# One block for layer 1's join, norm, routing and projections; shared expert in the prelude; output by scatter-add

## The chip, the cores and the metric

The kernel runs on one core of a Trainium2 chip, in float32 throughout. The metric is the device time of one launch in microseconds (us). The kernel before takes 2527.27 us, the median of three runs (2525.1 to 2533.32).

## What is computed

Two layers over S = 4096 tokens of D = 256 elements. Cut to what matters:

```python
xn = layernorm(x)
# layer 0: a state-space mixer and a mixture of experts on the same xn
ssd    = mixer(xn)                      # 32 heads of 64, chunks of 64, inner width 2048
idx, w = gate(xn)                       # sigmoid scores of 16 experts in 4 groups;
                                        # best 2 groups, then best 4 experts of those 8
routed = sum_k w_k * (silu(xn @ w1_e.T) * (xn @ w3_e.T)) @ w2_e.T     # F = 128
shared = (silu(xn @ w1_s.T) * (xn @ w3_s.T)) @ w2_s.T                 # FS = 256, every token
x = x + (ssd @ W_out.T + b_out) + (routed + shared)
# layer 1
xn = layernorm(x)
q, k, v = (sigmoid(4 * (batchnorm_over_tokens(xn @ W.T) - 1)) for W in (Wq, Wk, Wv))
attn = (q * k * scale) @ (v.T @ v per head) @ Wp.T + bp               # 16 heads of 16
ffn  = sum over the best 2 of 8 experts of p_e * (silu(xn @ W1.T) * (xn @ W2.T)) @ W3.T   # F = 512
x = x + attn + ffn
```

The batch norm needs the statistics of all tokens before any q, k or v can be used.

## The kernel before, in words

Tokens are held as T = 32 tiles of 128, in NG = 8 groups of BIG = 4 tiles (GT = 512 tokens). Every stage is a block in which each engine has an instruction stream of its own, and the streams meet in semaphores. `pipeline(total, drain, body)` calls a body for steps 0 to total + drain - 1, and a body works on the group of this step and on those of earlier steps (`s.back(n)`). Blocks follow each other with a barrier. The order in a stream is the order of the code; nothing plans it. SP and ACT queue plain transfers, POOL queues the indirect ones. PE multiplies, DVE is the vector engine, ACT the scalar engine, POOL GpSimd.

The stages in order:

- **norm of layer 0** (`norm_phase`, L186 to L320): loads x, statistics and xn on DVE (L235, L258), xn stored to DRAM rows, PE transposes it (L301), multiplies it by the small weights (L309, scores of the router and the decay's dt), turns the result back (L317). ACT keeps the transposed rows (L284) and the projection (L290); DVE keeps `small` (L264). The PSUM tiles of all three are double.
- **routing of layer 0** (`route_phase`, L324 to L493, with `decay_work`, L505 to L617): scores, ranks by pairwise comparison (`ranks`, L411), counts of tokens per expert by PE, positions by scan (L463), weights, and beside it the decay tables of the mixer (POOL L524 to L535, DVE in the middle L543, then PE, ACT, SP).
- **SSD** (`ssd_phase`, L648 to L1137): the mixer, to DRAM as `ssd_out`, its sum of squares as `ss`; POOL scatters the rows of tokens to their slots by expert (L812).
- **experts of layer 0** (`expert_phase`, L1149 to L1336): 144 tiles of 128 rows sorted by expert. SP loads row tile n and the weights of all experts in one queue; PE transposes the rows (L1305), DVE copies them (L1274), PE multiplies up (L1316), ACT applies silu (L1258), DVE multiplies (L1280), PE multiplies down (L1333), DVE copies (L1287), POOL scatters the result to y rows (L1235), one spare place per token and choice.
- **weights of layer 1 and of the shared expert** (L1793 to L1807): one block of loads.
- **join** (`join_phase`, L1340 to L1467): the shared expert on PE (up L1447, down L1456) and, per token tile, POOL sums the four expert rows in three additions (L1382 to L1386), DVE scales `ssd_out`, adds x, bias, expert sum and shared expert (L1422 to L1431), and takes the row statistics (L1434).
- **norm and routing of layer 1**: the same functions, smaller.
- **attention** (`attn_phase`, L1471 to L1658): 48 units of projection (8 groups times 6 column blocks, 4 matmuls each, L1520), statistics from PSUM by DVE (L1602), kept by ACT (L1567); coefficients; then the v stage (L1577, L1590, L1541) and the output stage (L1556, L1655). POOL adds the bias bp to all of xs, then issues the 64 scatters of slots (L500) that the experts of layer 1 read.
- **experts of layer 1**: 72 tiles, rows gathered by POOL, a result scattered to y rows by choice. Each of the slots is in a DRAM buffer with a place of its own.
- **last join** (`last_phase`, L1662 to L1699): loads both expert rows of each token, adds them and xs, stores the output.

The row tiles of the first expert stage are ordered in SP's stream like this (from L1195):

```python
for n in range(e_n):
    if n:
        sp.wait_ge(s_w, 32 * n)
    load(sp, n, s_w)
    if 2 + n < XR:
        row_tile(2 + n)
for n in range(XR, nt):
    row_tile(n)
```

## Time and profile before

| | us |
|---|---|
| median of three runs | 2527.27 |
| lowest, highest | 2525.1, 2533.32 |
| the profiled execution | 2528.29 |
| its span | 2526.6 |
| PE busy, mean granted clock | 2167.9, 0.94 |
| DVE, POOL, ACT busy | 1612.1, 1402.4, 1168.7 |

The span is the time between the first and the last instruction of the profiled execution. Busy time of an engine is the sum of its instructions, waits left out. The stages have different limits, so the table says only that PE is idle for 359 us in all; where, the windows by stage tell.

### The profile page before, as it was taken

How to read it: one execution, taken by the hardware profiler on the slowest of the kernel's cores; microseconds unless marked ns; L12 is line 12 of the kernel's file. 1: busy time of each engine (PE TensorE's matmuls, PEld its weight loads, DVE VectorE, ACT ScalarE, POOL GpSimd, SP SyncE). 2: the span in 40 equal slices, each digit the busy share in tenths (PEclk: the TensorE clock that was granted, in tenths of full speed). 3: DMA queues.
4: the chain of work that ended last, by engine and by line, in shares of the span. 5: the costliest groups of instructions: out<-in, count | busy, mean ns of one | idle time of the engine just before them, and what ended most of it. 6: DMA issues, size and time to landing. Idle time of an engine off the chain costs nothing. (4 is left out here: it accounts for less than half of the span.)

```text
span 2526.6 us, 40315 instructions
## 1 busy us (share of the span) xinstructions
PE 2167.9 (86%) x12164; PEld 1575.0 (62%) x12164; DVE 1612.1 (64%) x3418; ACT 1168.7 (46%) x2637; POOL 1402.4 (56%) x1300
## 2 busy tenths in 40 slices
PE   4048999999999999999999499978669879999991
PEld 2026777777777777777777288854334656666661
DVE  4978888888888888888887155547854532222223
ACT  2036777777777777777776022211023421111110
POOL 0315777777777777777777266655527223333320
PEclk9569999999999999999999899988879889999996
DMA  8744455554554554544543545547520053111115
GB/s 285 269 105 122 145 144 144 139 153 136 152 152 128 150 152 136 160 137 142 152 134 97 158 146 153 150 136 220 180 69 1 1 156 119 47 44 46 47 38 208
DMA packets 196622, 331.68 MB, mean 131 GB/s; under 512 B 60096, under 2 KB 132160, under 8 KB 196160
## 3 DMA queue, kind: packets, MB, share of 16 engines
q1 hardware_dynamic: 159664, 242.71, 33.2%
q0 software_dynamic: 22016, 54.79, 6.7%
q10 hardware_dynamic: 14736, 31.61, 3.4%
q8 instruction: 109, 1.79, 0.3%
q14 instruction: 97, 0.79, 0.1%
HBM read 245.02 MB, written 83.85 MB: 130 GB/s over the span
## 5 line engine op out<-in xcount | busy, mean ns | idle before, releaser
L945 DVE SCALAR_TENSOR_TENSOR m_cv<-m_hp,conv,m_cv 128x256 f32<-128x256 f32 x864 | 417.0, 483 | 112.3 <-ACT m_cv L844 91.1
L1316 PE MATMUL e_u<-wup,e_xgT 128*128 x1152 | 425.3, 502 | 6.1 <-DVE e_xgT L1274 4.6
L1258 ACT ACTIVATE e_sil<-e_u 128x128 f32<-128x128 f32 (+1 forms) x216 | 83.0, 384 | 576.6 <-PE e_u L1316 576.6
L1033 PE MATMUL m_hp<-xnT,wpj 128*128 128x259 f32 x1152 | 306.4, 389 | 28.5 <-PEq L144 25.6
L771 POOL TENSOR_TENSOR m_er<-m_er,m_cT 128x1024 f32<-128x1024 f32 x128 | 301.9, 2359 | 45.4 <-DVE m_ar L952 45.4
L882 ACT ACTIVATE m_ar<-m_ar,m_ta 128x128 f32<-128x128 f32 x1024 | 319.1, 392 | 0.8
L1316 PEld LDWEIGHTS e_u<-wup,e_xgT 128*128 128x128 f32 x1152 | 203.8, 192 | 134.3 <-issue 114.7
L1041 PE MATMUL m_gp<-xnT,wpj 128*128 128x256 f32 x1024 | 268.1, 384 | 11.3 <-ACT m_gT L862 11.3
L1033 PEld LDWEIGHTS m_hp<-xnT,wpj 128*128 128x128 f32 x1152 | 215.2, 193 | 89.7 <-issue 48.2
L1092 PE MATMUL m_out<-wo,m_gT 128*128 128x256 f32 x1024 | 242.9, 380 | 0.0
L778 POOL TENSOR_TENSOR m_hdd<-m_hdt,m_tb 128x512 f32<-128x512 f32 x128 | 130.8, 1041 | 193.6 <-DVE m_hdt L960 193.6
L862 ACT ACTIVATE m_gT<-m_gp,bias 128x256 f32<-128x256 f32 x256 | 121.5, 474 | 230.1 <-PE m_gp L1041 230.0
L1333 PE MATMUL e_d<-wdn,e_hidT 128*128 x864 | 222.8, 381 | 1.0 <-DVE e_y L1287 1.0
L1092 PEld LDWEIGHTS m_out<-wo,m_gT 128*128 128x128 f32 x1024 | 193.0, 190 | 47.8 <-issue 23.9
L1235 POOL DMA_INDIRECT y_rows<-e_y,e_tab x72 | 70.7, 982 | 268.5 <-DVE e_y L1287 266.8
L1280 DVE SCALAR_TENSOR_TENSOR e_hid<-e_sil,e_tab,e_u 128x512 f32<-128x512 f32 x72 | 53.8, 748 | 254.8 <-ACT e_sil L1258 254.8
L1041 PEld LDWEIGHTS m_gp<-xnT,wpj 128*128 128x128 f32 x1024 | 178.4, 190 | 35.8 <-ACT m_gT L862 19.1
L1235 POOL DMA_INDIRECT y_rows<-e_y,e_target x144 | 140.6, 976 | 99.3 <-DVE e_y L1287 98.0
L812 POOL DMA_INDIRECT rows_by_slot<-m_xrow,posi x128 | 172.6, 1348 | 32.4 <-issue 29.4
L844 ACT ACTIVATE m_cv<-m_hp,m_bsum,conv 128x256 f32<-128x256 f32 x288 | 160.6, 558 | 60.4 <-PE m_hp L1033 58.9
L1333 PEld LDWEIGHTS e_d<-wdn,e_hidT 128*128 128x128 f32 x864 | 147.5, 191 | 23.8 <-issue 2.0
L978 DVE SCALAR_TENSOR_TENSOR m_y<-m_hT,dcol,m_yt 128x128 f32<-128x128 f32 x512 | 143.2, 342 | 23.7 <-PE m_yt L1081 23.7
(244 smaller groups left out, 3923.6 us busy)
## 6 DMA issues: line engine op xcount, KB each, us to landing
m_ar<-acum_rows_dram SPq DMA_DIRECT2D x512, 128.0 KB, 3.8
m_er<-eacum_rows_dram SPq DMA_DIRECT2D x128, 512.0 KB, 4.2
rows_by_slot<-blank_rows ACTq DMA_DIRECT2D x1, 18576.0 KB, 76.6
e_xg<-rows_by_slot SPq DMA_DIRECT2D x144, 129.0 KB, 2.3
m_xrow<-xn_rows SPq DMA_DIRECT2D x32, 512.0 KB, 5.0
j_yg<-y_rows SPq DMA_DIRECT2D x32, 512.0 KB, 4.1
xn_rows<-n_xn SPq DMA_DIRECT2D x16, 512.0 KB, 3.6
wup<-in_w SPq DMA_DIRECT2D x8, 1024.0 KB, 5.6
```

Source lines behind the costliest of these rows:

```text
L771: g.tensor_tensor(er[:, t], er[:, t], middle(cT[:, t * P:(t + 1) * P], HQ), ALU.mult).then_inc(scaled.sem, 1)
L812: pool.indirect_dma_start(by_slot, bass.IndirectOffsetOnAxis(posi[:, i * TB + t, r:r + 1], 0), xrow[:, t, r, :], None).then_inc(s_scat[t], 16)
L844: a(cv[:, n % 6, :], hp[n % 2][:, OLD:PW], ACT.Identity, bias=bsum[:, c:c + 1], scale=conv[:, c, OLD:TAPS]).then_inc(heva.sem, 1)
L882: ins = a(row, row, ACT.Exp, bias=ta[:, t, q * HQ + h:q * HQ + h + 1])
L945: v_.scalar_tensor_tensor(o, hp[n % 2][:, j:j + BLK], conv[:, c, j:j + 1], o, ALU.mult, ALU.add).then_inc(tapped.sem, 1)
L978: ins = v_.scalar_tensor_tensor(y1[:, cols], hT[:, conv_of(cc), t * P:(t + 1) * P], d_col[:, cc:cc + 1], yt[s % 2][:, cols], ALU.mult, ALU ...
L1033: ins = mm(hp[n % 2][:, 0:PW], w_proj[:, kd, col:col + P], xpad[:, kd, ds(i * BLK, PW)], start=kd == 0, stop=kd == KD - 1)
L1041: ins = mm(gp[:, 0:BLK], w_proj[:, kd, cc * P:(cc + 1) * P], xpad[:, kd, ds(i * BLK + OLD, BLK)], start=kd == 0, stop=kd == KD - 1)
L1092: ins = mm(out_ps[:, t * D:(t + 1) * D], gT[:, q % 2 * CQ + c, t * P:(t + 1) * P], w_out[:, cc, :], start=s == 0 and c == 0, stop=cc == CH ...
L1235: pool.indirect_dma_start(y_dram, bass.IndirectOffsetOnAxis(row_of(n), 0), y[:, n % YR, :], None).then_inc(s_y[n % YR], 16)
L1316: ins = nc.tensor.matmul(u_ps[a.slot(2)][b][:, 0:width], xgT[:, a.slot(2), c, :], wup[:, c, ds(e * (2 * f) + b * width, width)], start=c = ...
L1333: ins = nc.tensor.matmul(d_ps[d.slot(2)][:, 0:D], hidT[:, d.slot(2), c * P:(c + 1) * P], wdown[:, ds(e * (FC * D) + c * D, D)], start=c == ...
```

## The change

- The shared expert leaves the join. A class `Shared` holds it; groups 0 to 3 run beside the norm of layer 0, groups 4 to 7 beside its routing. PE issues `up` and `down`, ACT copies, POOL multiplies and adds b_out, SP stores the result to a new DRAM array `shared_rows`. For its PSUM tiles those of the norm become single. In the norm, `up` comes in steps 3 to 10, behind the norm's own matmuls of the step; in the routing PE issues all `up` and `down` calls, the decay's sums ahead of the last two `up`, and only then the two matmuls of the counts. On POOL the multiplies stand behind the decay's work.
- The routing of layer 0 ranks the 8 candidates of the two picked groups and not all 16. Most writes of the decay tables go from DVE to ACT.
- In the experts of layer 0, SP issues row tiles 2 to 11 ahead of weights 1 to 15; later row tiles are issued by ACT, 8 tiles ahead. A class `Join` works beside: SP loads layer 1's weights, x, `ssd_out` and `shared_rows` by groups, and DVE adds x, scaled `ssd_out` and shared rows in two operations per token tile, at expert tiles 40, 43, 46 and so on.
- The weight block, join, norm, routing and attention of layer 1 become `bridge_phase`. A step takes a group: four expert rows loaded in halves, two POOL additions per half, one DVE addition into xs, row statistics and moments of the group, xn, transposes, small projection, and three units of the qkv projection. 24 units stand behind the steps, beside the routing on DVE. Unit statistics are taken from SBUF. v.T @ v is accumulated in PSUM. The bias bp is added by groups on DVE. Behind the routing POOL issues the 64 scatters of slots. xs is stored to the output array.
- In the experts of layer 1 POOL's scatter becomes an indirect scatter with addition, straight into the output, each waiting for the landing of the one before; places for no token lie out of bounds. The y rows and the last join are removed.

Cut to its core:

```diff
+class Shared:
+    def __init__(self, nc, ctx, sem, tag, xnT, w13s, w2s, b_out, sh_dram, groups):
+        sb = lambda n, s, d=F32: ctx.enter_context(nc.sbuf_tensor(tag + n, s, d))
+        ps = lambda n: ctx.enter_context(nc.psum_tensor(tag + n, [P, GT], F32))
...
+    def up(self, pe, j):
+        i, c = divmod(j, 2)
+        g = self.groups[i]
+        if j:
+            pe.wait_ge(self.s_kept, j)
+        for bank, off in ((self.h1, 0), (self.h3, FS)):
+            for kd in range(KD):
+                ins = self.nc.tensor.matmul(bank[:], self.w13s[:, kd, off + c * P:off + (c + 1) * P],
+                                            self.xnT[:, kd, ds(g * GT, GT)], start=kd == 0, stop=kd == KD - 1)
+        ins.then_inc(self.s_up, 1)
+    def down(self, pe, i):
+        pe.wait_ge(self.s_hs, 2 * i + 2)
+        for u in range(BIG):
+            if u % 2 == 0 and i:
+                pe.wait_ge(self.s_dk, 2 * i - 1 + u // 2)
+            for c in range(FS // P):
+                ins = self.nc.tensor.matmul(self.d_ps[u // 2][:, u % 2 * D:(u % 2 + 1) * D], self.hs[:, i % 2, c, u * P:(u + 1) * P],
+                                            self.w2s[:, c, :], start=c == 0, stop=c == FS // P - 1)
+            if u % 2:
+                ins.then_inc(self.s_dn, 1)
...
+    def keep_up(self, act, j):
+        act.wait_ge(self.s_up, j + 1)
+        if j >= 2:
+            act.wait_ge(self.s_hs, j - 1)
+        self.nc.scalar.activation(self.sil[:, j % 2, :], self.h1[:], ACT.Silu)
+        self.nc.scalar.activation(self.h3c[:, j % 2, :], self.h3[:], ACT.Copy).then_inc(self.s_kept, 1)
+    def keep_down(self, act, i):
+        if i:
+            act.wait_ge(self.s_st, i * 16)
+        for half in range(2):
+            act.wait_ge(self.s_dn, 2 * i + half + 1)
+            self.nc.scalar.activation(self.out[:, 2 * half:2 * half + 2, :].rearrange("p t d -> p (t d)"),
+                                      self.d_ps[half][:], ACT.Copy).then_inc(self.s_dk, 1)
+    def multiply(self, pool, j):
+        i, c = divmod(j, 2)
+        pool.wait_ge(self.s_kept, j + 1)
+        if i >= 2:
+            pool.wait_ge(self.s_dn, 2 * i - 2)
+        self.nc.gpsimd.tensor_tensor(self.hs[:, i % 2, c, :], self.sil[:, j % 2, :], self.h3c[:, j % 2, :],
+                                     ALU.mult).then_inc(self.s_hs, 1)
...
+    def add_bias(self, pool, i):
+        pool.wait_ge(self.s_dk, 2 * i + 2)
+        self.nc.gpsimd.tensor_tensor(self.out[:], self.out[:], middle(self.b_out[:], BIG), ALU.add).then_inc(self.s_b, 1)
+    def store(self, sp, i):
+        sp.wait_ge(self.s_b, i + 1)
+        sp.dma_start(tokens(self.sh_dram, self.groups[i] * BIG, BIG), self.out[:]).then_inc(self.s_st, 16)
...
-        t_ps = [[ps(f"t{r}{c}") for c in range(KD)] for r in range(2)]
-        p_ps, q_ps = [ps("p0"), ps("p1")], [ps("q0"), ps("q1")]
-        LATE = 5
-        PARTS = 1 if known else 2
+        t_ps = [ps(f"t{c}") for c in range(KD)]
+        p_ps, q_ps = ps("p"), ps("q")
+        LATE = 4
...
+                    j = s.n - 3
+                    if 0 <= j < UPS:
+                        side.keep_up(act, j)
+                    if j > 0 and j % 2 == 0 and j <= UPS:
+                        side.keep_down(act, j // 2 - 1)
...
+                    if 0 <= j < UPS:
+                        side.up(pe, j)
+                    if j > 0 and j % 2 == 0 and j <= UPS:
+                        side.down(pe, j // 2 - 1)
...
+        cmp = sb("cmp", [P, T, C8, C8])
...
+        for j in range(UPS):
+            if j == EARLY:
+                side.down(pe, EARLY // 2 - 1)
+                pe.wait_ge(s_adt, 1)
...
+            side.up(pe, j)
+            if j % 2 == 0 and j and j != EARLY:
+                side.down(pe, j // 2 - 1)
+        side.down(pe, UPS // 2 - 1)
+        pe.wait_ge(s_rowc, 2)
...
                 if sorted_rows:
                     row_tile(0)
                     row_tile(1)
-                    for n in range(e_n):
-                        if n:
-                            sp.wait_ge(s_w, 32 * n)
+                    load(sp, 0, s_w)
+                    for n in range(2, XR):
+                        row_tile(n)
+                    for n in range(1, e_n):
+                        sp.wait_ge(s_w, 32 * n)
                         load(sp, n, s_w)
-                        if 2 + n < XR:
-                            row_tile(2 + n)
-                    for n in range(XR, nt):
-                        row_tile(n)
+                    sp.wait_ge(s_w, 32 * e_n)
+                    if beside:
+                        beside.sync(sp)
...
+                def add_rows(n):
+                    pool.wait_ge(s_yk, n + 1)
+                    if n == 0:
+                        pool.wait_ge(s_first, NG * 16)
+                    else:
+                        pool.wait_ge(s_y[(n - 1) % YR], (n - 1) // YR * 16 + 16)
+                    pool.indirect_dma_start(y_dram, bass.IndirectOffsetOnAxis(row_of(n), 0), y[:, n % YR, :], None,
+                                            bounds_check=S - 1, oob_is_err=False,
+                                            compute_op=ALU.add).then_inc(s_y[n % YR], 16)
...
+                def next_rows(n):
+                    act.wait_ge(s_hid, n - XR + 1)
+                    act.wait_ge(s_target, n - XR + 1)
+                    act.dma_start(xg[:, n % XR, :], by_slot[n * P:(n + 1) * P, :]).then_inc(s_xg[n % XR], 16)
...
+    def tile(self, dve, n):
+        t, rest = divmod(n - 40, 3)
+        if rest or not 0 <= t < T:
+            return
+        v = self.nc.vector
+        g, u = divmod(t, BIG)
+        if u == 0:
+            dve.wait_ge(self.s_in[g % 2], (g // 2 + 1) * 48)
+        x = self.xs[:, t, :]
+        v.scalar_tensor_tensor(x, self.mr[:, g % 2, u, :], self.ss[:, t:t + 1], x, ALU.mult, ALU.add).then_inc(self.s_done, 1)
+        dve.wait_ge(self.s_done, 2 * t + 1)
+        v.tensor_tensor(x, x, self.sr[:, g % 2, u, :], ALU.add).then_inc(self.s_done, 1)
...
+    PER = 3
...
+        def units(s):
+            first = (s - 2) * PER
+            return range(max(0, first), max(0, min(first + PER, PER * NG)))
+        AFTER = range(PER * NG, UNITS)
...
+                def y_half(h):
+                    g, half = divmod(h, 2)
+                    if g >= 2:
+                        sp.wait_ge(s_x, g - 1)
+                    sp.dma_start(yg[:, g % 2, half * 2:half * 2 + 2].rearrange("p t k d -> p t (k d)"),
+                                 tokens(by_token, g * BIG + half * 2, 2)).then_inc(s_yg[h % 4], 16)
+                for h in range(4):
+                    y_half(h)
+                sp.wait_ge(s_zero, 1)
+                sp.dma_start(table.rearrange("(p a) b -> p a b", p=P), fill[:]).then_inc(s_zeroed, 16)
+                for g in range(NG):
+                    if g + 2 < NG:
+                        y_half(2 * g + 4)
+                        y_half(2 * g + 5)
+                    sp.wait_ge(s_xn, g + 1)
+                    sp.dma_start(tokens(rows, g * BIG, BIG), xn[:, g % XN]).then_inc(s_row[g % XN], 16)
...
+                for h in range(2 * NG):
+                    g, half = divmod(h, 2)
+                    pool.wait_ge(s_yg[h % 4], (h // 4 + 1) * 16)
+                    a = yg[:, g % 2, half * 2:half * 2 + 2]
+                    g_.tensor_tensor(a[:, :, 0:2, :], a[:, :, 0:2, :], a[:, :, 2:4, :], ALU.add).then_inc(s_pc, 1)
+                    pool.wait_ge(s_pc, h + 1)
+                    g_.tensor_tensor(a[:, :, 0, :], a[:, :, 0, :], a[:, :, 1, :], ALU.add).then_inc(s_ys, 1)
...
+                pool.wait_ge(s_zeroed, 16)
+                pool.wait_ge(s_rt, 1)
+                scatter_slots(pool, posi, pay, table, range(T), k_n, s_scat)
+                pool.wait_ge(s_scat, T * k_n * 16)
...
+                def step(s):
+                    if s.inside(NG):
+                        at = slice(s.n * BIG, (s.n + 1) * BIG)
+                        dve.wait_ge(s_ys, 2 * s.n + 2)
+                        v.tensor_tensor(xs[:, at, :], xs[:, at, :], yg[:, s.n % 2, :, 0, :], ALU.add).then_inc(s_x, 1)
+                        dve.wait_ge(s_x, s.n + 1)
+                        for u in range(BIG):
+                            t = s.n * BIG + u
+                            ins = v.bn_stats(lst[:, t, :], xs[:, t, :])
+                        ins.then_inc(s_lst, 1)
+                        dve.wait_ge(s_lst, s.n + 1)
+                        st, m, vr, w = lst[:, at, :], mean[:, at], var[:, at], tmp[:, at]
+                        moment(v.tensor_tensor(m, st[:, :, 1], st[:, :, 4], ALU.add))
+                        moment(v.tensor_scalar(m, m, 0.5, None, ALU.mult))
+                        moment(v.tensor_tensor(w, st[:, :, 1], st[:, :, 4], ALU.subtract))
+                        moment(v.scalar_tensor_tensor(w, w, 0.25, w, ALU.mult, ALU.mult))
+                        moment(v.tensor_tensor(vr, st[:, :, 2], st[:, :, 5], ALU.add))
+                        moment(v.scalar_tensor_tensor(vr, vr, 1.0 / D, w, ALU.mult, ALU.add))
+                        moment(v.tensor_scalar(vr, vr, LN_EPS, None, ALU.add))
...
+                    p = s.back(3)
+                    if p.inside(NG):
+                        reached(dve, s_q, p)
+                        v.tensor_copy(small[:, ds(p.n * BIG, BIG), :],
+                                      q_ps[:].rearrange("p (t c) -> p t c", t=BIG)[:, :, 0:e_n]).then_inc(s_qc, 1)
+                    for n in units(s.n - 1):
+                        unit(n)
+                pipeline(NG, 3, step)
...
-def last_phase(nc, sem, xs, y_dram, out):
...
-                expert_phase(nc, own, "e1_", k, rows, table1, None, etab1, wup, wdn, E1, F1, NT1, y1, load)
+                expert_phase(nc, own, "e1_", k, rows, table1, None, etab1, wup, wdn, E1, F1, NT1, out, load, s_first=s_out)
-            last_phase(nc, own, xs, y1, out)
```

## Rows read from the trace of the kernel before

**Rows 1.** Windows by stage: window, length, busy time (instructions), clock, DMA share, GB/s
```profile
core 0: us, PE busy (x) PEld busy (x) DVE busy (x) ACT busy (x) POOL busy (x), PEclk, DMA share, GB/s
0.00:64.10 64.10, 26.73 (x128) 17.99 (x128) 27.24 (x90) 14.65 (x27) 2.37 (x12) 0.94 0.82 286
64.10:162.50 98.40, 10.66 (x28) 5.37 (x29) 87.10 (x126) 15.72 (x31) 20.96 (x12) 0.55 0.54 188
162.50:1394.60 1232.10, 1181.50 (x8224) 926.36 (x8224) 1015.73 (x2121) 898.75 (x1999) 913.05 (x673) 0.99 0.49 141
1394.60:1696.50 301.90, 260.38 (x1296) 203.83 (x1296) 147.25 (x432) 64.38 (x288) 169.66 (x289) 0.95 0.50 148
1696.50:2042.20 345.70, 266.41 (x904) 161.19 (x904) 206.65 (x417) 95.67 (x148) 156.37 (x171) 0.87 0.31 92
2042.20:2482.70 440.50, 422.26 (x1584) 260.26 (x1584) 108.56 (x216) 79.53 (x145) 139.96 (x144) 0.98 0.23 72
2482.70:2526.60 43.90, 0.00 (x0) 0.00 (x0) 19.59 (x16) 0.00 (x0) 0.00 (x0) 0.50 0.80 287
```

**Rows 2.** Timeline of layer 0's norm, ACT: start, duration, engine, line, operation
```profile
37.10 0.60 ACT L290 ACTIVATE n_proj<-n_p 128x512 f32<-128x512 f32 x1 [3.29 <-PE n_p L309]
...
40.12 0.60 ACT L290 ACTIVATE n_proj<-n_p 128x512 f32<-128x512 f32 x1 [1.45 <-PE n_p L309]
```

**Rows 3.** Timeline of the join, PE: `up` of one group, `down` of one group
```profile
1718.08 3.72 PE L1456 MATMUL j_d<-w2s,j_hs 128*128 128x256 f32 x16 [1.41 <-DVE j_hs L1415]
...
1721.63 7.03 PE L1447 MATMUL j_h<-xnT,w13s 128*128 128x512 f32 x16
```

**Rows 4.** Timeline of layer 0's routing, POOL and DVE
```profile
85.09 2.95 POOL L535 TENSOR_SCALAR dt_z<-dt_e 128x1024 f32<-128x1024 f32 x1 [2.69 <-ACT exp_a L572]
...
129.73 1.89 DVE L463 TENSOR_TENSOR_SCAN r_incl<-ones,r_totals 128x32 f32<-128x32 f32 x16 [1.11 <-PE r_totals L375]
```

**Rows 5.** Waits of layer 0's experts (total, times, longest); timeline there and in the join
```profile
PE e_x_ps L1305 <- DMA e_xg<-rows_by_slot: 28.1, 9, 17.8
...
1681.34 0.35 DVE L1280 SCALAR_TENSOR_TENSOR e_hid<-e_sil,e_xg,e_u 128x128 f32<-128x128 f32 x1 [0.75 <-ACT e_sil L1258]
...
1718.45 0.43 DVE L1425 TENSOR_TENSOR j_acc<-j_acc,b_out_sb 128x256 f32<-128x256 f32 x1
```

**Rows 6.** Groups (busy, mean ns), timeline rows, a landing and a tile, as prices
```profile
L1520 PE MATMUL a_bank<-xnT,wqkv 128*128 128x512 f32 x192 | 85.4, 608 | 11.8 <-PEq L144 11.8
...
L771 POOL TENSOR_TENSOR m_er<-m_er,m_cT 128x1024 f32<-128x1024 f32 x128 | 301.9, 2359 | 45.4 <-DVE m_ar L952 45.4
...
L778 POOL TENSOR_TENSOR m_hdd<-m_hdt,m_tb 128x512 f32<-128x512 f32 x128 | 130.8, 1041 | 193.6 <-DVE m_hdt L960 193.6
...
1831.14 7.85 DVE L258 TENSOR_SCALAR n_xn<-xs,n_mean,n_rstd 128x256 f32<-128x256 f32 x24
...
l_yg<-y_rows ACTq DMA_DIRECT2D x8, 1024.0 KB, 10.9
...
73.35 2.35 POOL L530 TENSOR_TENSOR dt_u<-small,bias_dt 128x1024 f32<-128x1024 f32 x1
73.47 2.78 DVE L438 TENSOR_TENSOR r_masked<-r_masked,r_gsel 128x512 f32<-128x512 f32 x1
...
L1425 DVE TENSOR_TENSOR j_acc<-j_acc,b_out_sb 128x256 f32<-128x256 f32 x32 | 25.4, 793 | 1.1
...
1973.32 2.93 ACT L1577 ACTIVATE a_vs<-a_raw,a_a_b,a_a_s 128x512 f32<-128x512 f32 x4 [0.16 <-DVEq L1619]
...
L500 POOL DMA_INDIRECT table<-pay,posi x64: 954/958/1038, 1902.2 to 1981.8; - x64
```

**Rows 7.** Layer 1's experts: timeline of two tiles, the last scatter, a scatter's median landing
```profile
2452.50 0.43 DVE L1287 COPY e_y<-e_d 128x256 f32<-128x256 f32 x1 [0.79 <-PE e_d L1333]
...
2458.32 0.43 DVE L1287 COPY e_y<-e_d 128x256 f32<-128x256 f32 x1 [0.79 <-PE e_d L1333]
...
2475.77 0.96 POOL L1235 DMA_INDIRECT y_rows<-e_y,e_tab  x1 [1.70 <-DMA y_rows<-e_y,e_tab]
...
y_rows<-e_y,e_tab POOLq DMA_INDIRECT x72, 2.4
```

More of the change, by code:

```diff
@@ L190, in norm_phase @@
+def norm_phase(nc, sem, tag, k, xs, x_dram, xnT, rows, w_small, small, ns, loads, blank, shared, s_shared_w):
     ctx = ExitStack()
@@ L319, in step @@
                         ins.then_inc(s_q, 1)
[L320 to L337 removed]
+                    j = s.n - 3
@@ new lines, in route_phase @@
+def route_phase(nc, sem, k, small, posi, pay, etab, decay, s_blank, shared):
+    ctx = ExitStack()
+    e_n, k_n, nt = E0, K0, NT0
+    M = E0 // GR0
+    C8 = TG0 * M
+    sb = lambda n, s, d=F32: ctx.enter_context(nc.sbuf_tensor("r0_" + n, s, d))
+    ps = lambda n: ctx.enter_context(nc.psum_tensor("r0_" + n, [P, GT], F32))
+    with ctx, Semaphores(nc, sem) as own:
+        sc, sel, wgt, rank, pos, tmp, incl = (sb(n, [P, T, e_n]) for n in ("sc", "sel", "wgt", "rank", "pos", "rtmp", "incl"))
+        cmp = sb("cmp", [P, T, C8, C8])
+        gs, grank, pair, allowed, cum = (sb(n, [P, T, GR0]) for n in ("gs", "grank", "pair", "gsel", "gcum"))
+        pick = [sb(f"gpick{j}", [P, T, GR0]) for j in range(TG0)]
+        cand, rank8 = sb("cand", [P, T, C8]), sb("rank8", [P, T, C8])
+        gpc = sb("gcmp", [P, T, GR0, GR0])
@@ L355, in route_phase @@
[L355 to L356 removed]
+        s_sc, s_ch, s_sel, s_pre, s_cz, s_iota = (own("r0_" + n) for n in (
+            "scores", "route_chain", "selected", "counted", "comparisons_zeroed", "iotas"))
+        side = shared(ctx, own)
+        extra = decay(ctx, own, within, totals, side)
         W = T * e_n
@@ L536, in gpsimd, with gpsimd_late @@
         pool.sem_inc(s_den, 1)
+        v.memset(far[:], FAR).then_inc(s_far, 1)
+    def gpsimd_late(pool):
+        for j in range(UPS):
+            side.multiply(pool, j)
+            if j % 2 == 0 and j:
+                side.add_bias(pool, j // 2 - 1)
+        side.add_bias(pool, len(side.groups) - 1)
     def middle_of_vector(dve):
@@ L1525, in v_step @@
+                pipeline(NG, 2, step)
+                for n in AFTER:
+                    if n == AFTER[5]:
+                        pe.wait_ge(s_sel, 1)
+                        flat = sel[:].rearrange("p t e -> p (t e)")
+                        mm(within[:, 0:W], k["before"][:], flat, start=True, stop=True)
+                        mm(totals[:, 0:W], k["ones"][:], flat, start=True, stop=True).then_inc(s_pre, 1)
+                    unit(n)
                 def v_step(s):
@@ new lines, in _ @@
+                pipeline(NG, 3, step)
+                link = Chain(dve, s_rc)
+                dve.wait_ge(s_qc, NG)
+                dve.wait_ge(s_cz, 1)
+                for r in range(XN):
+                    dve.wait_ge(s_row[r], len(range(r, NG, XN)) * 16)
+                ranks(nc, link, rank[:], small, e_n, cmp)
+                link(v.tensor_scalar(sel[:], rank[:], float(k_n), None, ALU.is_lt))
+                dve.sem_inc(s_sel, 1)
+                link(v.tensor_reduce(row[:], small[:], AX.X, ALU.max))
@@ new lines, in _ @@
+                link(v.tensor_tensor(rt[:], small[:], bcast(row[:], e_n), ALU.subtract))
+                dve.sem_inc(s_e, 1)
+                dve.wait_ge(s_pre, 1)
+                tot = totals[:, 0:W].rearrange("p (t e) -> p t e", e=e_n)
+                for e in range(e_n):
+                    ins = v.tensor_tensor_scan(incl[:, :, e], k["ones"][:, 0:T], tot[:, :, e], 0.0, ALU.mult, ALU.add)
+                link(ins)
+                link(v.tensor_scalar(nti[:], incl[:, T - 1, :], 1.0 / P, (P - 1 - 63.5) / P, ALU.mult, ALU.add))
```

888 lines of the change are left out of this document (445 added, 443 removed).

## The prediction

> **What bounds the kernel now.** I read the windows of the stages first. Seven rows give the story [rows 1]: the norm of layer 0 (64.1 us, DMA share 0.82, PE busy 26.7), routing with the decay tables (98.4, DVE busy 87.1), the SSD stage (1232.1, PE busy 1181.5), experts of layer 0 (301.9, PE 260.4), the five small stages from shared expert to attention output (345.7, PE 266.4), the experts of layer 1 (440.5, PE 422.3), and what is left of the 2526.6 us span, a last join with no PE work. What is to be seen: SSD and both expert stages are PE bound, and the change leaves their matmuls as they are. The other stages sum to 552 us in which PE is idle for 248. The change packs work of those together, so the question is which other engine, queue or bank then ends each wait.
>
> Next I took the timelines inside those stages, the waits of the expert stage and the groups of the join and attention for prices. The sum is made against the profiled execution (2528.29 us, span 2526.6). The median of the runs shown, 2527.27, lies 1.0 under that execution, so a forecast span gets 0.7 added.
>
> **Norm of layer 0 with half of the shared expert.** The steady step is 3.02 us, which the two keeps of the projection show, each 0.60 us on ACT [rows 2]; PE sets it. Added on PE: 8 `up` calls at half of 7.03, and 4 `down` calls at 3.72 [rows 3], 28 + 15 = 43 us. None of it is beside other PE work, and the loads end before it starts, so all of it is on the path. The transposes have one pair of banks now: those of step s wait for ACT's copy of step s-1, and between stand the two copies of `keep_up`, 1.2 us by the 0.60 [rows 2], of which the matmul queue covers little since `up` itself waits for the copies. I take 2 us for each of four steps, 8. The new end of the block (multiply and bias add on POOL, store, its landing) stands behind the last `down` where formerly only a row store did: 3. Sum +54. Bounds: +30, if copies and a third of the matmuls fall into the gaps that the DMA leaves, and +65, if each of eight steps has a bubble of over 2 us and ScalarE changes its function table in steps.
>
> **Routing of layer 0 with the other half.** DVE is the bound and loses work: rank comparison among 8 candidates and not 16. But its scan at 129.73, 65.6 us into the stage, waits for the counts [rows 4], and the two matmuls for them now stand on PE behind all `up` and `down` calls, again 43 us, and those follow POOL's multiplies, which POOL issues only after its part of the decay, done at 88.04, 24 us in [rows 4]. 24 + 43 + 8 for the decay's sums between them gives 75: the counts come 9.4 us later. Behind them stood 32.8 us; about 9 of it, table writes that go to ACT or ahead, fall away. Net 0: the DVE work saved is hidden in a wait for PE. Bounds -15 (PE's chain packs well) and +15. The shared expert thus costs about 54 us in the prelude, and the join no longer pays it.
>
> **SSD** is unchanged: 0.
>
> **Experts of layer 0.** PE waited 28.1 us for row tiles, 17.8 of it once [rows 5]: row tile 12 stands on SP behind the weights of all experts. Row tiles 2 to 11 go ahead of weights 1 to 15 and the later ones go from ACT's queue, behind nothing but an activation that is done 8 tiles earlier: -28, and -2 for the lower clock behind such a gap. Ten row tiles now go ahead of weights 1; I cost that at nothing, since expert 0 has several tiles to run meanwhile. Added: per three tiles two DVE operations of 128x256, two inputs in SBUF, 0.43 each [rows 5], with the waits 1.0. DVE's spare time ahead of the hidden product is 0.75 [rows 5]; the extra is at most 0.4 and mostly felt by PE, which waits for the copy of transposed rows behind it: 32 x 0.37 = +12. Bounds 0 and +25. Sum -18.
>
> **The bridge**, against 345.7 us. Fill: the first 2 MB and POOL's sums, 13. Then eight steps, and for each engine I sum the step. PE: 3.02 as in norm 0 and three projection units, 4 x 0.445 = 1.78 each (85.4 us for 48) [rows 6]: 8.4. POOL: two times 2.36 + 1.04 (pair sums of 1024 and 512 elements) = 6.8 [rows 6]. DVE: x add 1.3 (four times 0.43 without three fixed parts), eight of 0.33 (statistics and xn) 2.6, seven moments that wait for each other, about 0.25 each (an estimate for operations this small), 1.8, two small ones 0.5, three unit statistics of twice 0.33, 2.0: 8.2 [rows 5, 6]. Loads: 1 MB landed in 10.9 us with four in flight [rows 6]; a buffer is asked for again after its x add, takes 9 to 11 us, then POOL 3.6, then up to 6 behind DVE's running step, for two groups: 10.3 per step.
>
> None of this has DVE and POOL in each other's way, and the trace shows that they are. A DVE multiply of two SBUF operands that started at 73.47 beside a POOL addition lasted 2.78 us and ended 0.55 behind POOL's end at 75.70 [rows 6]; in the join the same 128x256 addition has a mean of 0.79 where it took 0.43 alone [rows 5, 6]. That is 0.36 lost beside POOL additions of a quarter the length. The bridge has six such DVE operations a step (x add and five moments) and POOL operations of 2.36 and 1.04. By the join's loss, 0.8 each for a mean POOL operation of 1.7; as neighbours often share one wait I count four: +3.3. So a step is 11.5, DVE bound. Ends for it: 8.4 (PE) and 15.0 (DVE's 8.2 and all of POOL's 6.8).
>
> The Trainium skill ("SBUF — State Buffer", section "Who interferes with whom") says that a VectorE instruction with two SBUF inputs contends with a GpSimd one that reads SBUF, and that whoever comes first shuts the other out for the whole instruction. The rows agree, at 2.78 us. By that rule taken at its full length the step would be 15.0; rival 2 goes by it.
>
> Then 13 + 8 x 11.5 = 105; two steps in which PE drains the pipeline, 18; 24 units left over, 43; last statistics and coefficients 6: 172. The v and output stages took 68.9 (1973.32 to 2042.2) [rows 1, 6]; the DVE additions into vv go, POOL's bias becomes eight DVE additions of 1.3 that stand beside PE's v work: 68. The expert table's four operations 2 and the barrier 1: 243. POOL's 64 slot scatters (79.6 us between the first and last start, 1.26 each [rows 6]) begin behind the route, about 20 us after 123, and end at 224: hidden by 16 us, on the path if the bridge shrinks by more. The stages replaced cost 345.7, so -103. Bounds: -128 (8.4 a step) and -75 (15.0).
>
> **Experts of layer 1.** The output add takes the place of the scatter: each waits for the landing of the one before. It costs nothing if landing and issue fit into one tile's period, 5.82 us [rows 7]. A plain scatter lands in 2.4 us [rows 7]. No accumulating transfer is in the trace. The lower end is 2.4; an accumulate reads and writes, so twice that, 4.8, is my value; the high end is three times, 7.2. At 4.8 plus 0.3 for the semaphore the cover is 0.7 us. If the cover is gone the gathers stand behind it too, as they are on the same POOL queue, and PE starves.
>
> The Trainium skill ("DMA: Bandwidth & Descriptors", section "Rules for kernel authors") says that an accumulate reads its destination and writes it later with nothing holding the bytes, and to wait for the earlier transfer. That is why these stand one behind the other here. No run here shows one.
>
> **The end.** From the last scatter's start, 2475.77, to the end are 50.8 us [rows 1, 7]. What remains: 0.96 issue, up to 4.8 landing, 1.2 of waits: 7. So -44. Ends -46 and -40.
>
> **Sum:** 2526.6 + 54 + 0 - 18 - 103 - 44 = 2415.6, with 0.7 a median of 2416 us.
>
> **Rivals.**
> 1. *Better packing.* PE bounds the bridge's step (8.7 to 9), -21, and the shared expert costs the prelude 20 less: 2376. For it: POOL's work is 6.8 of a step and loads may come just late enough to spread it. Against: the rows of contention above. Chance 0.17.
> 2. *Contention in full.* DVE's step is 15.0: +28, 2444. For it: the 2.78 us row; POOL starts its next sums at the instant at which DVE starts the x add. Against: over half of DVE's step has one SBUF input. Chance 0.15.
> 3. *The accumulate is the bound of the last experts* (slower than before). Price: 72 x (landing + 0.3 - 5.82). At 7.2 this is 72 x 1.68 = +121: 2537. It hurts from a landing of 5.5 on, and the kernel is slower than before from about 7.1. For it: two passes over memory and a software queue, unseen here. Against: 128 rows are little data, and most of the 2.4 is fixed. Chance 0.10.
> 4. *It does less than it says*: the landing is near 6 (+36), or the prelude costs its ceiling of 65 + 15 and e0's DVE additions their 25: 2455 to 2500. Chance 0.08.
>
> **The numbers.** My forecast has 0.50, its own range 2395 to 2440. With rivals 1 and 2 the range 2372 to 2452 holds 0.8. A measurement of this kernel tells about 0.3%, 7.6 us, from no change. Faster by more: 0.50 + 0.17 + 0.15 and most of rival 4, 0.89. Slower: rival 3 less its shorter landings, 0.09. Same: 0.02.
>
> **What the profile after would show.** The prelude ends near 217 us and not 162.5, with DVE waiting for the counts' matmuls in the routing; waits of PE for row tiles gone in the first expert stage, and the gap between hidden products grown by some 0.4 on every third tile; eight bridge steps 11.5 apart, with additions of two SBUF inputs on DVE well over their lone time and PE waiting for xn; slot scatters done before the output stage; in the last experts a period of 5.82 with no wait of PE for gathered rows; under 8 us behind the last output add. A step of 8.5 says rival 1, one of 15 rival 2, a period over 5.9 rival 3. A SSD stage of another length, or a prelude under 190 us, would break the sum where I feel safest.

## The result and the profile after

The changed kernel takes 2456.89 us (median of 8 runs, 2450.18 to 2458.86) beside 2528.3 for the kernel before (8 runs on the same chips): ratio 0.9714, 95% interval 0.9702 to 0.9726. It is faster, by 71 us. The forecast was 2416 and 2372 to 2452, so the direction was right, but the gain was forecast at 111 us and is 71, and the time lies 5 us above the range that was given a chance of 0.8.

The windows of the changed kernel by the same stages (columns as in [rows 1]; a stage ends where the next one's first instruction starts):

```profile
core 0: us, PE busy (x) PEld busy (x) DVE busy (x) ACT busy (x) POOL busy (x), PEclk, DMA share, GB/s
0.00:118.50 118.50, 72.74 (x256) 43.35 (x257) 27.24 (x90) 31.75 (x55) 21.89 (x25) 0.97 0.72 259
118.50:225.00 106.50, 61.79 (x157) 33.73 (x157) 83.76 (x118) 36.61 (x58) 35.18 (x23) 0.77 0.32 106
225.00:1456.30 1231.30, 1180.98 (x8224) 925.28 (x8224) 1015.66 (x2121) 897.99 (x1999) 913.46 (x673) 0.99 0.49 141
1456.30:1761.20 304.90, 266.72 (x1296) 202.12 (x1296) 172.88 (x499) 67.40 (x291) 170.01 (x289) 0.95 0.62 192
1761.20:2007.20 246.00, 171.79 (x648) 107.00 (x648) 155.77 (x310) 83.60 (x135) 133.32 (x105) 0.84 0.30 104
2007.20:2443.30 436.10, 422.53 (x1584) 260.17 (x1584) 108.49 (x216) 79.48 (x145) 181.92 (x144) 0.98 0.35 71
2443.30:2451.70 8.40, 0.00 (x0) 0.00 (x0) 0.00 (x0) 0.00 (x0) 1.53 (x1) 0.61 0.01 0
```

The last two rows are cut at the start of the last output add, as the forecast's term of 50.8 us was [rows 7]; before, that cut lies at 2475.77, so the last experts took 433.6 and the end 50.8. Stage by stage:

| stage | before | after | difference | forecast |
|---|---|---|---|---|
| norm of layer 0 | 64.1 | 118.5 | +54.4 | +54 |
| routing of layer 0 | 98.4 | 106.5 | +8.1 | 0 |
| SSD | 1232.1 | 1231.3 | -0.8 | 0 |
| experts of layer 0 | 301.9 | 304.9 | +3.0 | -18 |
| bridge | 345.7 | 246.0 | -99.7 | -103 |
| experts of layer 1, to the last add | 433.6 | 436.1 | +2.5 | 0 |
| end | 50.8 | 8.4 | -42.4 | -44 |
| span | 2526.6 | 2451.7 | -74.9 | -111 |

Of the 36 us by which the span misses, 21 lie in the first expert stage and 8 in the routing. The rest up to the 41 us of the medians is that this profiled execution (2453.39) lies 3.5 under its median, where the one before lay 1.0 over the median of three that the forecast started from; the norm of layer 0 alone ended between 117.8 and 122.9 us in the traces of unchanged preludes below.

**Experts of layer 0.** The waits of the changed kernel there (total, times, longest):

```profile
DVE xs L1514 <- DMA j_sr<-shared_rows: 10.2, 1, 10.2
...
PE e_u L1443 <- DVE e_xgT L1397: 13.8, 27, 0.5
...
PE e_x_ps L1432 <- DVE e_xgT L1397: 10.8, 2, 10.2
...
PE e_x_ps L1432 <- DMA e_xg<-rows_by_slot: 3.6, 1, 3.6
```

The 28.1 us of [rows 5] are 3.6. In their place stand two others: DVE stood once for the join's first rows, 10.2 us, with PE behind it, and PE waits 27 times, 13.8 us in all, for the copy of the transposed rows. Where that comes from is in DVE's timeline over three expert tiles:

```profile
1601.22 0.35 DVE L1403 SCALAR_TENSOR_TENSOR e_hid<-e_sil,e_xg,e_u 128x128 f32<-128x128 f32 x1
1601.49 0.42 DVE L1410 COPY e_y<-e_d 128x256 f32<-128x256 f32 x1
1601.82 0.41 DVE L1397 COPY e_xgT<-e_x_ps 128x256 f32<-128x256 f32 x1
1603.72 0.35 DVE L1403 SCALAR_TENSOR_TENSOR e_hid<-e_sil,e_xg,e_u 128x128 f32<-128x128 f32 x1 [1.48 <-ACT e_sil L1381]
...
1605.97 0.48 DVE L1514 SCALAR_TENSOR_TENSOR xs<-j_mr,ss,xs 128x256 f32<-128x256 f32 x1
1606.48 0.42 DVE L1516 TENSOR_TENSOR xs<-xs,j_sr 128x256 f32<-128x256 f32 x1
1606.83 0.42 DVE L1397 COPY e_xgT<-e_x_ps 128x256 f32<-128x256 f32 x1
```

Read downwards, a join pair takes 0.86 us and stands directly ahead of the copy `e_xgT` (the last row), which is what PE's next `up` waits for. DVE's free time (1.48 us in the fourth row) lies on the other side of that copy, so the pair cannot use it.

**Routing of layer 0.** PE's timeline from the seventh `up` to the two matmuls of the counts, and DVE's scan behind them:

```profile
178.69 3.60 PE L209 MATMUL r_h<-xnT,w13s 128*128 128x512 f32 x8
184.40 5.40 PE L209 MATMUL r_h<-xnT,w13s 128*128 128x512 f32 x8 [2.10 <-ACT r_h3c L229]
192.31 5.41 PE L219 MATMUL r_d<-w2s,r_hs 128*128 128x256 f32 x16 [2.52 <-POOL r_hs L244]
197.55 1.02 PE L477 MATMUL r_within<-r_sel,before 128*128 128x512 f32 x2
198.41 1.02 PE L479 MATMUL r_totals<-r_sel,ones 128*128 128x512 f32 x2
...
199.47 1.89 DVE L541 TENSOR_TENSOR_SCAN r_incl<-ones,r_totals 128x32 f32<-128x32 f32 x16 [9.49 <-PE r_totals L479]
```

DVE stood 9.49 us for the counts; they stand behind an `up` and a `down` that nothing in the routing needs. The first `up` takes 3.60 us at a granted clock of 1.00 (2.4 GHz). The second, behind a wait of 2.10 us, takes 5.40 for the same work, and the `down` behind a wait of 2.52 takes 5.41 where another took 3.62 (start 158.11). The mean granted clock is 0.68 in either, so PE ran for a part of each at the lower level, 1.2 GHz (0.5).

**Bridge.** DVE and POOL at the start of its second step:

```profile
1776.99 1.27 POOL L1634 TENSOR_TENSOR b_work<-b_work 128x512 f32<-128x512 f32 x1
1777.17 1.10 DVE L1817 TENSOR_TENSOR b_tmp<-b_lstats 128x4 f32<-128x4 f32 x1
1778.22 2.33 POOL L1632 TENSOR_TENSOR b_work<-b_work 128x1024 f32<-128x1024 f32 x1
1778.31 2.26 DVE L1818 SCALAR_TENSOR_TENSOR b_tmp<-b_tmp 128x4 f32<-128x4 f32 x1
1780.61 0.17 DVE L1819 TENSOR_TENSOR b_var<-b_lstats 128x4 f32<-128x4 f32 x1
...
1781.86 2.33 POOL L1632 TENSOR_TENSOR b_work<-b_work 128x1024 f32<-128x1024 f32 x1
1781.95 2.27 DVE L1821 TENSOR_SCALAR b_var<-b_var 128x4 f32<-128x4 f32 x1
```

An operation on four elements per partition takes 0.17 us alone and 1.10 to 2.27 when a POOL addition has just begun; each ends within 0.04 us of POOL's end. x additions start at 1773.48 and, the eighth, at 1857.42: 12.0 us a step. The steps are not alike, though, 8.4 to 14.2 us, and the longest shows a second cause:

```profile
1799.45 2.34 POOL L1632 TENSOR_TENSOR b_work<-b_work 128x1024 f32<-128x1024 f32 x1 [9.21 <-DMA b_work<-y_rows]
...
1806.82 3.39 DVE L1807 TENSOR_TENSOR xs<-xs,b_work 128x1024 f32<-128x1024 f32 x1 [8.51 <-POOL b_work L1634]
```

POOL stood 9.21 us for rows that SP had asked for only at 1793.13, behind the store of xn, and DVE stood 8.51 us for POOL's sums. Over the seven steps DVE stood 13.3 us for POOL in this way, and it was busy for 65.7 of 84 us.

**Last experts.** The output add on the page's list of transfers and the plain gather beside it:

```profile
e_xg<-xn_rows,e_tab POOLq DMA_INDIRECT x72, 2.8
out<-e_y,e_tab POOLq DMA_INDIRECT x72, 3.8
```

It lands in 3.8 us (a plain one in 2.4 [rows 7]), and hidden products still follow each other by 5.82 us (starts at 2200.90 and 2206.72). Only at the very end, where the last copies of DVE follow each other by 2.66 us, do the additions fall behind, each waiting for the landing of the one before:

```profile
2439.76 1.55 POOL L1340 DMA_INDIRECT out<-e_y,e_tab  x1 [1.99 <-DMA out<-e_y,e_tab]
2440.34 0.42 DVE L1410 COPY e_y<-e_d 128x256 f32<-128x256 f32 x1 [2.24 <-PE e_d L1460]
2443.28 1.55 POOL L1340 DMA_INDIRECT out<-e_y,e_tab  x1 [1.97 <-DMA out<-e_y,e_tab]
```

The last transfer starts 9.8 us behind the last hidden product and not 7.6 as before: 2.2 of this stage's 2.5 us.

### The profile page after: what moved, and what is told of

Read it like the earlier page. It is cut to its first block and busy times, and to the rows that moved or that the text cites. A ratio compares the mean times of both kernels' runs of the same rounds, so it can differ in the third digit from the quotient of the medians.

```text
span 2451.7 us, 40252 instructions
## 1 busy us (share of the span) xinstructions
PE 2176.6 (89%) x12164; PEld 1571.6 (64%) x12164; DVE 1563.8 (64%) x3353; ACT 1196.8 (49%) x2681; POOL 1457.3 (59%) x1257
## 5 line engine op out<-in xcount | busy, mean ns | idle before, releaser
L1443 PE MATMUL e_u<-wup,e_xgT 128*128 x1152 | 423.5, 501 | 17.2 <-DVE e_xgT L1397 13.8
L1340 POOL DMA_INDIRECT out<-e_y,e_tab x72 | 112.8, 1566 | 229.7 <-DVE e_y L1410 192.1
L1193 PEld LDWEIGHTS m_out<-wo,m_gT 128*128 128x128 f32 x1024 | 193.0, 190 | 47.8 <-issue 23.9
```

Of the source, the lines that this page charges most:

```text
L1193: ins = mm(out_ps[:, t * D:(t + 1) * D], gT[:, q % 2 * CQ + c, t * P:(t + 1) * P], w_out[:, cc, :], start=s == 0 and c == 0, stop=cc == CH ...
L1443: ins = nc.tensor.matmul(u_ps[a.slot(2)][b][:, 0:width], xgT[:, a.slot(2), c, :], wup[:, c, ds(e * (2 * f) + b * width, width)], start=c = ...
```

## The experiments

Each was run once, all_four and best five times. Single times of the same code differ by up to 9 us (2450.18 to 2458.86 for the changed kernel), in the traces mostly in the norm of layer 0, so the stage is compared and not the span. Stages differ by less: the first expert stage took 302.3 to 305.2 us in the seven traces in which its code is that of the changed kernel, and the bridge 246.0 to 248.1 in six.

### join_slot: the join's operations behind the copy

```diff
@@ step of DVE in expert_phase
                         v.tensor_copy(xgT[...], x_ps[:, 0:D]).then_inc(s_xk, 1)
+                    if beside:
+                        beside.tile(dve, s.n)
                     a = s.back(1)
...
-                    if beside:
-                        beside.tile(dve, s.n)
@@ Join.tile
-        if rest or not 0 <= t < T:
+        if rest > 1 or not 0 <= t < T:      # rest 0: scale and add, rest 1: add the shared rows
```

> The two DVE operations of the join are issued behind the copy of the transposed rows, one per expert tile instead of both in one, so that they fall into the time in which DVE waits for silu (0.75 us in the kernel before). Same operations, same loads, same waits otherwise. Theory 'place in the order': in the changed kernel they stand directly ahead of the copy that PE waits for, so that three tiles take 6.0 us and not 5.2; then here three tiles take 5.2 to 5.3 again and the first expert stage falls from 304.9 us to about 282 (the 10.2 us wait for the first rows stays). Rival 'traffic': the additional loads of 12 MB or DVE's added busy time itself slow the stage, wherever the operations stand: three tiles stay at 5.8 or more and the stage at 300 or more.

The first expert stage took 284.0 us (1456.3 to 1740.3), 20.9 less, span 2433.7. Its DVE timeline:

```profile
1602.45 0.41 DVE L1397 COPY e_xgT<-e_x_ps 128x256 f32<-128x256 f32 x1
1602.78 0.49 DVE L1518 SCALAR_TENSOR_TENSOR xs<-j_mr,ss,xs 128x256 f32<-128x256 f32 x1
1603.66 0.35 DVE L1405 SCALAR_TENSOR_TENSOR e_hid<-e_sil,e_xg,e_u 128x128 f32<-128x128 f32 x1 [0.40 <-ACT e_sil L1381]
...
1604.26 0.41 DVE L1397 COPY e_xgT<-e_x_ps 128x256 f32<-128x256 f32 x1
1604.59 0.42 DVE L1514 TENSOR_TENSOR xs<-xs,j_sr 128x256 f32<-128x256 f32 x1
1605.34 0.35 DVE L1405 SCALAR_TENSOR_TENSOR e_hid<-e_sil,e_xg,e_u 128x128 f32<-128x128 f32 x1 [0.33 <-ACT e_sil L1381]
```

Behind each join operation DVE still waits for silu, 0.40 and 0.33 us: both are hidden. Traffic and count of operations are unchanged, so the place in the order was the cost, and the rival falls. The run moves the operations and also spreads each pair over two tiles; how much either does alone was not separated.

### join_later: the join begins at expert tile 46

```diff
-        t, rest = divmod(n - 40, 3)
+        t, rest = divmod(n - 46, 3)
```

> The join begins at expert tile 46 and not 40; everything else is as in the changed kernel. Theory 'late loads': the first group's x, ssd_out and shared rows are asked for behind all weights and land about 10 us after DVE wants them, and DVE, then PE, stand for 10.2 us with a lower clock behind it. Six tiles more are 10.4 us, so the wait is at most 1 us and the first expert stage takes about 304.9 - 10 - 3 = 292. Rival 'the wait moves': the weights or the group loads are late for another reason (the queue is held by row tiles), and the wait comes back at tile 46 or at the second group: stage over 300.

The stage took 292.5 us (1457.1 to 1749.6), 12.4 less. DVE no longer waits for the join's rows, which was 10.2 us. The rest fits the clock behind that wait: in the changed kernel the granted clock was 0.55 from 1545.0 to 1551.5, and PE is busy for 264.2 us here where it was 266.7.

### rows_early: the row tiles alone, in the kernel before

The change's lines for SP and ACT (row tiles 2 to 11 ahead of weights 1 to 15, the rest by `next_rows`) put into the kernel before, without `Join`.

> The kernel before with one part of the change alone: row tiles 2 to 11 ahead of weights 1 to 15 and the later ones from ACT's queue. Theory: the 28.1 us of waits of PE for row tiles and the low clock behind the longest go, and nothing else changes: first expert stage 301.9 - 30 = 272, span about 2497. Rival: weights now come later, or row tiles issued by ACT hold its activations, and PE waits for those: stage 285 or more.

The stage took 269.1 us (1395.9 to 1665.0), span 2494.2: -32.8 for this part alone. PE's waits for row tiles there:

```profile
PE e_x_ps L1309 <- DMA e_xg<-rows_by_slot: 3.5, 1, 3.5
```

So in the changed kernel this stage gains 32.8 us, and `Join` gives back 35.8 (304.9 less 269.1). join_slot and join_later account for 20.9 and 12.4 of these when each is run alone.

### store_late: row stores behind the next loads

```diff
-                for g in range(NG):
+                for g in range(NG + 1):
                     if g + 2 < NG:
                         y_half(2 * g + 4)
                         y_half(2 * g + 5)
-                    sp.wait_ge(s_xn, g + 1)
-                    sp.dma_start(tokens(rows, g * BIG, BIG), xn[:, g % XN])...
+                    if g:
+                        sp.wait_ge(s_xn, g)
+                        sp.dma_start(tokens(rows, (g - 1) * BIG, BIG), xn[:, (g - 1) % XN])...
```

> In the bridge SP issues the store of a group's normalised rows one turn later, behind the loads of the next group; everything else is as in the changed kernel. Theory 'load cycle': a step of 12.0 us is half a cycle of load (8), POOL's sums (7.5), x addition, and the 4 to 5 us in which SP stands for xn ahead of the next load; without these the step is 9.5 to 10 and the bridge falls from 246.0 to about 229. Rival 'contention': the step is set by DVE and POOL shutting each other out, so that earlier loads change nothing: 11.5 or more a step, bridge 240 or more.

The bridge took 242.2 us (1759.8 to 2002.0), 3.8 less, and x additions followed by 11.6 us (1772.21 to the eighth at 1853.1). The expected 229 did not come. DVE no longer stands for POOL's sums behind the fill, but it is busy for 75.0 of 81 us where it was 65.7 of 84: operations that are held have taken the place of the waits. So the load cycle was there, and taking it away is worth little.

### half_sums: POOL's sums of half the length

`[:, :, 0:2, :]` becomes `[:, :, 0:2, 0:D // 2]` in POOL's first addition, and so in the second, on top of store_late.

> As store_late, and POOL's sums of the expert rows in the bridge are made for the first 128 of 256 columns alone (left out: the other half). Loads, waits and the number of operations are the same. In store_late a step takes 11.6 us and the bridge 242.2. Theory 'contention': DVE's moments wait for whole POOL operations of 2.3 and 1.3 us; with half the length a step is 9 to 9.8 and the bridge 224 to 230. Rival 'loads': the step is set by when the expert rows land, and shorter sums give back only their own 3.5 us once per two steps: 10.5 or more a step, bridge 234 or more.

The bridge took 220.7 us (1760.1 to 1980.8), 21.5 less than with store_late; x additions start at 1770.17 and, the eighth, at 1830.19, 8.6 a step. POOL's operations hold the step. The kernel leaves out the sums of the other 128 columns. But this shortens both POOL's own work of some 7 us and what DVE waits for it, which the next one tries to separate.

### aggr: moments with one input each, POOL as it was

```diff
-                        moment(v.tensor_tensor(m, st[:, :, 1], st[:, :, 4], ALU.add))
...
-                        moment(v.tensor_scalar(vr, vr, LN_EPS, None, ALU.add))
+                        for u in range(BIG):
+                            ins = v.bn_aggr(lmv[:, s.n * BIG + u, :], lst[:, s.n * BIG + u, :])
+                        moment(ins)
+                        moment(v.tensor_scalar(var[:, at], lmv[:, at, 1], LN_EPS, None, ALU.add))
```

> As store_late, and in the bridge the seven operations of the row moments, five of which have two inputs in SBUF, become four aggregations and one addition with one input each. Nothing is left out. Theory 'contention': in store_late a step takes 11.6 us because those five wait for whole POOL operations; without them only the x addition can be held. A step is 9.5 to 10.3 and the bridge 229 to 234 (242.2 in store_late). Rival: half_sums gained because POOL was done sooner and loads were asked for sooner, not because DVE was let through: bridge 239 or more.

The bridge took 237.2 us (1761.6 to 1998.8): 5.0 less than store_late, between the two expectations, at 10.7 a step. The four aggregations take 0.38 us together and are not held. What still is:

```profile
1782.60 3.27 DVE L1808 TENSOR_TENSOR xs<-xs,b_work 128x1024 f32<-128x1024 f32 x1 [5.05 <-POOL b_work L1635]
...
1789.56 7.37 DVE L1830 TENSOR_SCALAR b_xn<-xs,b_lmv,b_rstd 128x256 f32<-128x256 f32 x4
1796.85 1.21 DVE L1808 TENSOR_TENSOR xs<-xs,b_work 128x1024 f32<-128x1024 f32 x1
...
1800.37 1.38 DVE L1830 TENSOR_SCALAR b_xn<-xs,b_lmv,b_rstd 128x256 f32<-128x256 f32 x4
```

The x addition takes 3.27 or 1.21 us by what POOL does, and so does the normalisation, which has one input of this size: four operations take 7.37 or 1.38. All 32 of them took 14.2 us in the changed kernel, 23.9 in store_late and 27.7 here, and so the bridge kept little of what the moments gave back: moments and aggregations took DVE 28.1 us in store_late and 9.0 here, but x additions and normalisations took 7.0 more, and DVE stood 5.05 for POOL. In all the moments were some 5 us of the bridge by this pair of traces, and 10.2 by the pair all_four and best below. How the rest of half_sums' 21.5 divides between the x addition, the normalisation and POOL's own length was not separated.

### counts_early: the counts' matmuls ahead of the last calls

```diff
             side.up(pe, j)
+            if j == EARLY:
+                pe.wait_ge(s_rowc, 2)
+                counts()                    # the two matmuls that stood behind extra["tensor"](pe)
```

> In the routing of layer 0 PE issues the two matmuls of the counts right behind the seventh 'up' (ends at 182.3 in the changed kernel; what they read is ready at 183.9) and not behind the eighth 'up' and the last two 'down'. Theory 'behind the shared expert': DVE stood 9.5 us for them; now its scan begins at about 190 and not 199.5, and the stage takes 98 to 100 us and not 106.5, unless ACT's last copies (behind a 14.6 us wait for a store) are the next bound, which gives 101. Rival: the decay's tables or stores end the stage anyway: 105 or more.

The stage took 98.1 us (117.8 to 215.9), 8.4 less: the order on PE was the cost.

### route_light: the shared expert left out of the routing

`up`, `down`, their copies and products are empty for groups 4 to 7, and b_out is stored for them.

> In the routing of layer 0 the shared expert's matmuls, copies and products for the last four groups are left out, and b_out is stored in their place. Theory: the reduced comparison alone makes this stage DVE bound at about 106.5 - 9.5 (wait for the counts) - 7 (wait for POOL behind the exponential that ACT issues behind two copies) = 90, and the whole of the 16 us is the shared expert's price there. Rival: the stage is held by the decay's tables and stores, or DVE is slowed by POOL as much as before: 98 or more.

The stage took 81.5 us (118.4 to 199.9), less than the 90 expected: DVE's own work is shorter too, 75.0 us busy where it was 83.8. The shared expert's price in the routing is 25 us and not 16, and the routing without it is 16.9 us shorter than in the kernel before.

### plain_scatter: without the addition

`compute_op=ALU.add` is taken out of the last transfer.

> In the experts of layer 1 POOL's transfer writes its rows without adding; the wait for the landing of the one before stays. Left out: the addition, so a token keeps one expert's rows alone. Theory 'covered': the accumulate costs 0.6 us more on POOL (1.56 and not 0.98) and lands later, but fits into the 5.8 us of a tile; without it the period stays 5.8 and only the last two or three transfers at the end are shorter: last experts and end together fall by 2 to 5 us of 444.5. Rival 'bound': the serialised additions hold the gathers on the same queue and so PE: the stage falls by 10 us or more.

From the first instruction of the last experts to the end it took 441.4 us (2012.2 to 2453.6), 3.1 less than 444.5. A transfer lands in 2.5 us and its issue takes 1.01 us and not 1.57. The period of a tile did not change; 1.2 us came off the last few transfers and 1.9 off what follows the start of the last one. So the addition was on the path only at the end.

### all_four and best

all_four is join_slot, join_later, store_late and counts_early together; best has aggr's moments as well.

> The changed kernel with join_slot, join_later, store_late and counts_early together. If the parts add: 20.9 of join_slot, of join_later's 12 some 11, 3.8 of store_late and about 6 of counts_early, 42 in all, span 2410, median about 2414, ratio to the kernel before 0.955. First expert stage 272, which is what row tiles alone give. If they do not add, most likely because the earlier stages end in the same queue's waits: 2420 to 2430.

Median 2414.67 us (5 runs), ratio 0.9544, interval 0.9526 to 0.9562: the expected 2414. The trace is of the slowest of the five (2421.37) and gives back 32 us, not 42. The first expert stage took 275.6 us, 29.3 less than in the changed kernel and 6.5 over rows_early; the routing 97.5; the bridge 246.2, so store_late's 3.8 us did not show again. Where the other runs gain the remaining 10 us, no trace shows.

> all_four with aggr's moments. If aggr gives 8 to 12 us here as well: median 2403 to 2407, ratio to the kernel before 0.950 to 0.952. If in all_four the bridge is held by something else (its bridge took 246.2 us and not 242): no gain over 2414.7.

Median 2410.0 us (5 runs), ratio 0.9522, interval 0.9497 to 0.9547. It is the fastest kernel of this study, but its interval overlaps with all_four's, so the medians do not settle what aggr adds. The traces say more: the bridge took 236.0 us, 10.2 less than in all_four, and the first expert stage 274.0.

## Why the prediction was wrong

- **Norm of layer 0, +54: right**, +54.4. PE's busy time rose by 46.0 us where 43 were forecast.
- **Routing, 0: wrong by 8**, within its bounds. The step that failed is "24 + 43 + 8 gives 75": the scan began 81.0 us into the stage. Three `up` ran before the first `down` could start (26.1 us into the stage), so 10.5 of the 43 were counted twice. Against that stood what was priced at nothing: waits of 8.6 us between the later calls, and the clock, with calls of 5.4 us where 3.5 to 3.7 is the price (6.9 us in all behind the first 26). That DVE's saved work hides in a wait for PE was right: counts_early gives 8.4 us back. By route_light this stage is 16.9 us of saved work less 25.0 for the shared expert, so the shared expert costs the prelude some 79 us (54.4 and 25.0) and not 54.
- **SSD, 0: right**, -0.8.
- **Experts of layer 0, -18: this is the step that sank the forecast**, by 21 of 36 us. The row tiles' gain was right (-30 forecast, -32.8 alone). The additions, "32 x 0.37 = +12", were mis-sized: I set DVE's spare 0.75 us ahead of the hidden product against them, but the operations stand on the other side of the copy, where there is nothing to spare, and join_slot shows 20.9 for it. And I gave the join's first rows no wait at all: SP asks for them behind the weights, and they cost 12.4 us (join_later). The bound of +25 for `Join` was too low: it costs 35.8.
- **Bridge, -103: the sum is right within 3, its account of a step only in part**, so some luck is in it. A step took 12.0 us where 11.5 was taken, and the first x addition began after 12.3 where 13 was. But "DVE bound" was taken as DVE busy for all of 11.5, and it was busy for 9.4 of 12.0. Of the rest 1.9 a step is DVE standing for POOL's sums, whose loads stood behind a wait for xn on SP that I had not read. The contention that the rows of before showed is there, and it reaches operations that I had not counted among my six: the four normalisations of a group, with one input of that size. How much of a step it sets is bounded and not settled: 5.0 or 10.2 us of the bridge for the moments (aggr, best), 21.5 with POOL's own length (half_sums). The last slot scatter began 235.5 us into the stage, where all were to be done at 224; it was still ahead of the last store of xs.
- **Last experts, 0: nearly right**, +2.5. The landing of 4.8 that I chose was 3.8, and one tile's period covers it. What was left out is the tail: the last two tiles' additions wait for each other, 2.2 us. PE's first gathered rows came 8.8 us into the stage in both kernels.
- **End, -44: right**, -42.4.
- **The rivals.** Contention in full (15.0 a step) did not come, nor did a slower accumulate. What spoke against it, that operations with one SBUF input are spared, does not hold for all of them. Rival 4, "it does less than it says", comes nearest: its time of 2455 to 2500 holds the result. Of its conditions the DVE additions of the first expert stage (e0) came, at 35.8 us beyond the 25 that it named. The prelude stayed under its ceiling (62.5 of 80 us) and the landing was far from 6, so that its time holds the result is in part luck.

The Trainium skill ("SBUF — State Buffer", section "Who interferes with whom") lists copies, casts and `tensor_scalar` among what can take the pair that VectorE shares with GpSimd. The trace agrees: the `tensor_scalar` with one input took 2.27 us beside a POOL addition and 0.17 alone, and four of 128x256 took 7.37 and 1.38 in aggr.

## What to carry to other kernels

An operation put beside a PE bound stage costs by what stands directly behind it in its engine's queue, not by that engine's idle share: find the instruction that the bound engine waits for, and put the addition behind it. Loads that are first used by such an addition need a check of their own, of when their queue comes to them. Matmuls that fill gaps on an otherwise idle PE are to be priced with the waits between them and the clock that they get: eight `up` and four `down` cost PE 46.0 us in the norm, at a granted clock of 0.97, and 51.1 in the routing, at 0.77. And where DVE and POOL share a step, taking held operations out can let others be held in their place.

## What the runs showed of the hardware

- A DVE operation on 4 elements per partition lasted 1.10 to 2.27 us beside a POOL addition of 1.27 to 2.33 us and 0.17 without, also with a single SBUF input (`tensor_scalar`). Four normalisations of 128x256, also `tensor_scalar`, took 1.38 us, and 7.37 beside POOL's additions in aggr. Four `bn_stats` took 1.41 us and four aggregations 0.38, beside them too.
- An indirect transfer with addition took 1.57 us to issue and 3.8 to land; without it 1.01 and 2.5.
- In the routing an `up` took 3.6 to 3.7 us, also behind waits of 1.18 us, and 5.4 to 6.4 behind waits of 2.1 to 6.9 us. The mean granted clock was 1.00 in the `up` at 178.69 us, 0.57 in the one of 6.43 us and 0.68 in the one of 5.40. A wait alone does not tell it: the last `down` of the norm took 3.72 us behind a wait of 2.52.
